# Attention outputs repacked by DMA to dense tiles, softmax sums inverted as 128x64 after a trip over DRAM, two matmuls a block in the output projection, tail pieces set back

## The chip, the cores and the metric

One Trainium2 chip, one core of it. The metric is device time in microseconds (us) of one execution. Engines are PE (TensorE), DVE (VectorE), ACT (ScalarE), POOL (GpSimd) and SP (SyncE); each runs its own instructions in order and waits on semaphores. SP issues nearly all DMAs, one after the other.

## What is computed

```python
x = x + tanh(g_xattn) * attention(layernorm(x), ctx)     # 8 batches, 512 tokens, 256 wide
x = x + tanh(g_ffn) * experts(layernorm(x))              # top 1 of 8 experts, 256 -> 1024 -> 256
def attention(x, mem):                                   # 16 heads of 16
    q = x @ Wq; k, v = split(concat(mem, x) @ Wkv)       # 1024 keys, causal over the last 512
    return softmax(q k^T / 4) v @ Wout + bout
```

## The kernel before

The kernel runs four blocks after each other: `setup` (constants, gates folded into Wout), `project` (queries, keys, values of all batches, written to DRAM as bf16 parts), `attend` (attention, layer norm, routing, rows scattered to DRAM sorted by expert) and `experts` (40 tiles of 128 sorted rows).

`attend` goes over 8 batches b of 4 quads q; a quad is 4 heads, and takes 16 steps u, so a place in a batch is written (q, u). The order of every engine is written out by hand. Steps 0 to 3 of a quad are key blocks 0 and 1 (group g = 0), and so on to g = 3. At each step PE makes key scores for ACT, which takes their exp (L943), and row scores one or two quads ahead for DVE, which takes row maxima (`maxima`, L683). PE multiplies exps and values into `psO` (L1016): rows 32h to 32h+15 hold head h's output, rows 32h+16 to 32h+31 its softmax sums, in the band of four rows that belongs to the quad. PE holds two banks `psA` for rows and three `psS` for columns, so it soon waits for a DVE or an ACT that lags.

What becomes of `psO` (names touched by the change): at u = 2 of the next quad ACT copies it to `raw[q]` (L951). POOL adds the four raw tiles to `lsum` (`gather`, L630), so that each quad's band holds its sums. In the next batch's quad 0 DVE inverts `lsum` in four pieces of 128x128 at steps 4, 5, 7, 8 and spreads each quad's inverse over 32 rows by four shuffles into `hT` (`sums`, L698, L707, steps 10, 11, 13, 14); POOL multiplies (`divide`, L636) into `ot[q]`. The projection `project_out` (L1026) takes four fp32 matmuls for each of 4 blocks of 128 tokens, as only 16 of each 32 rows in `ot` are used; `wout` has the same gaps and holds the bias in a row of sums, where sum times inverse is one. The work of the finished batch b-1 is called its tail. It is cut into pieces that lie at places of batch b: `TAIL_ROW` for pieces on PE that end in `psA` (0 to 3 are the projections), `TAIL_COL` for those that end in `psS`, `TAIL_DVE` for DVE's 22. ACT's `normal` (L924) makes the normalised rows at (2, 2) and (2, 3).

SP's order in a quad (`body` in `attend`): `load_stack` (12 DMAs, L119), `load_v` (L125), in q < 2 half of an expert's W2 to `stage` (L594), in q = 3 the residual rows (L565), then `send_shift` (L570), which waits for ACT's copy of the shifts at u = 11 (L956). Batch 0 has no tail. Batches 1 to 7 hold the tails of 0 to 6; the tail of batch 7 runs by itself after the loop, beside the loading and splitting of the expert weights W1: `load_w1` (SP, L401, loads 0 to 3 of 2 MB each, loads 2 and 3 behind `w1_lo[0]` and `w1_lo[1]`), `high_w1` (ACT, L407), `low_w1` (DVE for parts 0, 2, 3 and POOL for part 1, L413). POOL's order there is gather, divide, low_w1 of part 1, rstd, scatter. ACT's is the copy of `psO`, high_w1 of parts 0, 1, 2, normal, two copies of `hT`, high_w1 of part 3, the copy to `redT` (L919), gates.

Of the kernel before, what the change touches and what calls it, by code (L numbers as in the profile page):

```python
# [20 lines left out]
SN = DH // QUADS  # L21
# [107 lines left out]
def project(nc, c, ar, x, ctx, wq, wkv, parts_d, v_d):  # L129

    with ExitStack() as s:
# [46 lines left out]
        with nc.Block() as block:  # L178
# [39 lines left out]
            def _(pool):  # L218
# [79 lines left out]
            def _(act):  # L298
# [21 lines left out]
                def body(i, p, last):  # L320
# [12 lines left out]
                    if isinstance(i, int) and i == 0:  # L333
                        act.wait_ge(ones_set, (1 + QUADS) * (p + 1))
# [81 lines left out]
def attend(nc, c, ar, x, w1, b1, w2, parts_d, v_d, rows_d):  # L416
# [7 lines left out]
    with ExitStack() as s:  # L424
# [47 lines left out]
        ge, gs = (a[0:1, 0:TILES * E].rearrange("p (t e) -> p t e", e=E) for a in (lsum, osb))  # L472
        b1n = osb[0:E * FC, 0:P]
# [17 lines left out]
        o_out, l_out, l_inv, r_out, ot_done = (sem(n) for n in ("o_out", "l_out", "l_inv", "r_out", "ot_done"))  # L491
        raw = [osb] + ot[1:]
# [29 lines left out]
        TAIL_ROW = {(1, 2): 0, (1, 4): 1, (1, 6): 2, (1, 8): 3, (2, 13): 7, (3, 5): 8}  # L522
        TAIL_COL = {(2, 6): 4, (2, 8): 5, (2, 10): 6}
# [37 lines left out]
        with nc.Block() as block:  # L561
            @block.sync
            def _(sp):
# [8 lines left out]

                sp.dma_start(b1n, b1.rearrange("e (c p) -> (e c) p", p=P)).then_inc(bias_in, 16)
# [43 lines left out]
            def _(pool):  # L617
# [53 lines left out]
                gather(B - 1, QUADS - 1)  # L671
# [7 lines left out]
            def _(dve):  # L679
# [13 lines left out]
                def sums(tb, part):  # L693

                    if part < 4:
                        dve.wait_ge(l_out, (QUADS - 1) * (tb + 1))
                        piece = lsum[:, part * P:(part + 1) * P]
                        ins = dve.reciprocal(piece, piece)  # L698
                        if part == 3:
                            ins.then_inc(l_inv, 1)  # L700
                    else:
                        q = part - 4
                        dve.wait_ge(l_inv, tb + 1)
                        if q >= 2:
                            dve.wait_ge(ot_done, QUADS * tb + q - 1)
                        dve.sem_inc(passed_dve, 1)
                        dve.stream_shuffle(hT[:, q % 2, :], lsum[:],  # L707
                                           [DH + SN * q + k % SN for k in range(32)]).then_inc(r_out, 1)

# [11 lines left out]
                def tail(tb, b, kind, name):  # L721
# [6 lines left out]
                    def x1(n):  # L728
                        if n == 0:
                            dve.wait_ge(x_in, 16 * tb + 16)  # L730
# [91 lines left out]
                TAIL_DVE = ((1, 2), (1, 4), (1, 6), (1, 8), (1, 9), (1, 9), (1, 10), (1, 11), (1, 12), (1, 13), (1, 15), (2, 13),  # L822
                            (2, 14), (2, 15), (3, 0), (3, 1), (3, 2), (3, 3), (3, 4), (3, 5), (3, 6), (3, 7))
                SUMS = {4: 0, 5: 1, 7: 2, 8: 3, 10: 4, 11: 5, 13: 6, 14: 7}

                def body(b, first, last):
# [3 lines left out]
                    for q in range(QUADS):  # L830
                        for u in range(16):
# [9 lines left out]
                            if q == 0 and u in SUMS and not first:  # L841
                                sums(b - 1, SUMS[u])
# [48 lines left out]
                for part in range(8):  # L891
                    sums(B - 1, part)
# [626 lines left out]
```

## Time and profile before

| | |
|---|---|
| median of 3 runs | 1320.26 us (1319.96 to 1320.64) |
| profiled execution, its own time | 1319.6 us |
| its span, first to last instruction | 1317.9 us |
| PE busy | 1184.6 us (90%) |
| DVE, ACT, POOL busy | 872.5, 718.7, 296.7 us |
| mean granted PE clock | 0.956 |
| setup and `project` | 0 to about 201 us |
| `attend`, start and batch 0 | about 201 to 325 us |
| batches 1 to 7 | about 325 to 1017 us |
| last tail and W1 | about 1017 to 1074 us |
| `experts` | about 1074 to 1318 us |

Times are read from the span's start. Idle time of an engine counts only where the engine that sets the end waits for it. A quad's length is read between two of ACT's copies at u = 11. A granted clock of 1.00 is 2.4 GHz, 0.50 is 1.2 GHz.

### The profile page before, as it was taken

What the parts mean: (1) busy time and instruction counts of PE and PEld (TensorE: products, weight loads), DVE (VectorE), ACT (ScalarE), POOL (GpSimd) and SP (SyncE); (2) the same over time, 40 slices, a digit from 0 to 9 for tenths busy, and PEclk for the clock granted to TensorE, in tenths of its full rate; (3) what the DMA queues carried; (4) which work ended last, traced back from release to release, by engine and by line L of the source; (5) the groups of instructions that cost most, each with busy time, mean ns of one, the idle gap of its engine ahead of it and who ended that gap; (6) DMA issues with size and microseconds to landing.
All of it is one profiled execution on the core that took longest, in us unless ns stands there. A gap on an engine that the chain in (4) does not pass through costs nothing. (4 is left out here: it accounts for less than half of the span.)

```text
span 1317.9 us, 29188 instructions
## 1 busy us (share of the span) xinstructions
PE 1184.6 (90%) x9266; PEld 677.4 (51%) x9267; DVE 872.5 (66%) x1493; ACT 718.7 (55%) x1585; POOL 296.7 (23%) x275
## 2 busy tenths in 40 slices
PE   3998987999999999999999999999998429999997
PEld 1655552443544544444534444444442318999997
DVE  7443327778768768768768867867861636666765
ACT  1554550767567567566566566666666514444443
POOL 5433330001202202202202202202202421111111
PEclk9999995999999999999999999999999659999999
DMA  3599951747438437437536635634401646666663
GB/s 128 218 296 261 353 233 53 129 68 125 70 62 142 73 54 123 98 54 120 101 53 109 113 53 105 117 53 96 76 2 57 232 157 229 237 227 230 224 232 112
DMA packets 85381, 180.36 MB, mean 137 GB/s; under 512 B 11534, under 2 KB 52177, under 8 KB 79058
## 3 DMA queue, kind: packets, MB, share of 16 engines
q1 hardware_dynamic: 81874, 171.24, 52.2%
q0 software_dynamic: 3456, 8.46, 1.8%
q8 instruction: 29, 0.48, 0.1%
q14 instruction: 22, 0.18, 0.1%
HBM read 91.36 MB, written 46.35 MB: 104 GB/s over the span
## 5 line engine op out<-in xcount | busy, mean ns | idle before, releaser
L683 DVE TENSOR_REDUCE nm<-psA 128x1 f32<-128x640 f32 (+3 forms) x512 | 510.8, 1017 | 156.5 <-PE psA L987 153.6
L943 ACT ACTIVATE wide<-psS 128x512 f32<-128x512 f32 (+1 forms) x896 | 451.3, 573 | 245.2 <-PE psS L1007 126.4
L1004 PE MATMUL psS<-W 104*128 104x512 bf16 (+3 forms) x1024 | 298.7, 347 | 25.0 <-ACT wide L943 23.8
L1016 PE MATMUL psO<-wide,W 128*32 128x512 f32 (+3 forms) x2048 | 229.3, 532 | 0.0
L1004 PEld LDWEIGHTS psS<-W 104*128 104x128 bf16 x1024 | 92.4, 98 | 241.3 <-ACT wide L943 183.3
L985 PE MATMUL psA<-W 96*128 96x512 bf16 x512 | 201.8, 394 | 12.2 <-PEq L178 7.5
L986 PE MATMUL psA<-W 96*128 96x128 bf16 (+3 forms) x512 | 157.3, 307 | 0.0
L1344 ACT ACTIVATE g<-fH,b1T 128x128 f32<-128x128 f32 x320 | 91.5, 369 | 117.7 <-PE fH L1433 112.3
L1433 PE MATMUL fH<-hh,wide 128*128 128x128 bf16 x1920 | 122.1, 221 | 5.0 <-DVE hh L1370 5.0
L1433 PEld LDWEIGHTS fH<-hh,wide 128*128 128x128 bf16 x1920 | 115.2, 99 | 7.4 <-issue 5.7
L987 PE MATMUL psA<-mask_q,identb 128*128 128x128 bf16 x512 | 115.1, 225 | 0.0
L1444 PE MATMUL fY<-W,gh 128*128 x640 | 111.3, 273 | 0.4
L1007 PE MATMUL psS<-mask_k,identb 128*128 128x128 bf16 x512 | 99.2, 220 | 0.0
L278 DVE SCALAR_TENSOR_TENSOR rest<-psQ,part 128x512 f32<-128x512 f32 x48 | 32.0, 682 | 88.8 <-ACT part L311 82.6
L1444 PE MATMUL fY<-W,gl 128*128 x320 | 87.2, 273 | 0.0
L1324 POOL DMA_INDIRECT out_dram<-res,ids x40 | 39.5, 988 | 204.1 <-DVE res L1394 202.4
L987 PEld LDWEIGHTS psA<-mask_q,identb 128*128 128x128 bf16 x512 | 50.7, 99 | 66.5 <-issue 8.5
L630 POOL TENSOR_TENSOR lsum<-lsum,ot 128x512 f32<-128x512 f32 x16 | 20.2, 1265 | 285.6 <-ACT ot L951 278.9
L242 POOL TENSOR_TENSOR part<-rest,part 128x512 bf16<-128x512 f32 x48 | 55.9, 1168 | 100.9 <-ACT part L318 100.3
L1026 PE MATMUL psA<-wout,ot 128*128 128x256 f32 x256 | 64.8, 400 | 15.1 <-POOL ot L636 11.5
L985 PEld LDWEIGHTS psA<-W 96*128 96x128 bf16 x512 | 50.4, 98 | 45.7 <-DVE nm L683 13.9
L1016 PEld LDWEIGHTS psO<-wide,W 128*32 128x32 f32 x2048 | 43.8, 108 | 50.1 <-issue 32.0
(167 smaller groups left out, 1384.2 us busy)
## 6 DMA issues: line engine op xcount, KB each, us to landing
wide<-W SPq DMA_DIRECT2D x40, 1024.0 KB
W<-qk_parts SPq DMA_DIRECT2D x192, 128.0 KB, 5.2
qk_parts<-part SPq DMA_DIRECT2D x16, 1152.0 KB, 5.4
v_quads<-vs SPq DMA_DIRECT2D x8, 2048.0 KB, 7.6
W<-v_quads SPq DMA_DIRECT2D x32, 512.0 KB, 6.9
W<-qk_parts SPq DMA_DIRECT2D x192, 64.0 KB, 4.6
stage<-in_L_ffn_w_dram SPq DMA_DIRECT2D x16, 512.0 KB, 7.6
wide<-in_L_ffn_w_dram SPq DMA_DIRECT2D x4, 2048.0 KB, 7.8
```

Source lines behind the costliest of these rows:

```text
L683: dve.tensor_reduce(nm[q % 2][:, i, h:h + 1], ps[:, 0:TM + (i + 1) * P], AX.X, ALU.max, negate=True).then_inc(row_read, 1)
L943: act.activation(pr[g % 2][:, h, 512 * k:512 * k + width(bank)], psS[cols_r.bank(kind, "exp", q, u, k)][:, 0:width(bank)], ACT.Exp).then_i ...
L985: pe.matmul(ps[:, 0:TM], mine, ks[q][0:SROWS, h, 0:TM], start=True, stop=True)
L986: pe.matmul(ps[:, TM:nk], mine, ks[q][0:SROWS, h, TM:nk], start=True, stop=False)
L987: pe.matmul(ps[:, nk - P:nk], c["identb"][:], c["mask_q"][:], start=False, stop=True).then_inc(row_done, 1)
L1004: ins = pe.matmul(ps[:, at:at + nq], ks[q][0:SROWS + MROWS, h, kb * P:(kb + 1) * P], qs[q][0:SROWS + MROWS, h, q0:T], start=True, stop=not ...
L1007: ins = pe.matmul(ps[:, at:at + P], c["identb"][:], c["mask_k"][:], start=False, stop=True)
L1016: ins = pe.matmul(psO[32 * h:32 * h + 32, q0:T], vq[q][:, kb, h, :], pr[g % 2][:, h, at:at + T - q0], start=kb == 0, stop=kb == KB - 1)
L1026: ins = pe.matmul(ps[:, 0:D], ot[q][:, n * P:(n + 1) * P], c["wout"][:, q, :], start=q == 0, stop=q == QUADS - 1)
L1344: ins = act.activation(g[r % 2][:, f, :], psH[2 * (r % 2) + j][:, k, :], ACT.Gelu, bias=b1T[:, bass.ds(e * FC + f, 1)])
L1433: ins = pe.matmul(psH[2 * p + j][:, k, :], own[p][:, kc, a, f * P:(f + 1) * P], hh[p][:, kc, b, :], start=n == 1, stop=n == 3 * KC)
L1444: ins = pe.matmul(psY[p][:, 0:D], (gl if b else gh)[p][:, f, :], W2[:, bass.ds(at + (f * 2 + a) * D, D)], start=f == 0 and m == 0, stop=f ...
```

## The change

Each quad's `psO` still goes to a raw tile, of which two are left. From there SP moves the four 16-row outputs by DMA to a dense tile `pk[q // 2]` (128 rows of 8 heads) and the four sum rows to DRAM (`repack`: 8 DMAs a quad). `collect` loads a batch's sums as one 128x64 tile, DVE inverts it by one instruction at (0, 12), and `spread` (SP, behind quad 0's `send_shift`) stores the inverse to DRAM, waits, and reads it back by 16 DMAs, each of which repeats one head's row over 16 rows of `hT`. POOL adds the bias to the residual rows and multiplies two tiles instead of four; `gather`, the shuffles and the bias row go. The projection takes two matmuls a block. Tail pieces are set back by one or two steps, ACT's `normal` to (2, 4) and (2, 5). In `setup` Wout comes by one DMA instead of four, in `project` POOL sets each `vs` tile to 1.0 by one memset.

```diff
-SN = DH // QUADS
+CH = 8
+PK = 16 * 2 * HQ
...
-                    pool.memset(vs[p][:], 0.0).then_inc(ones_set, 1)
-                    pool.wait_ge(ones_set, (1 + QUADS) * p + 1)
-                    for q in range(QUADS):
-                        pool.memset(vs[p][:, q, :, :, DH + SN * q:DH + SN * (q + 1)], 1.0).then_inc(ones_set, 1)
-                        pool.wait_ge(ones_set, (1 + QUADS) * p + q + 2)
+                    pool.memset(vs[p][:], 1.0).then_inc(ones_set, 1)
...
-        TAIL_ROW = {(1, 2): 0, (1, 4): 1, (1, 6): 2, (1, 8): 3, (2, 13): 7, (3, 5): 8}
-        TAIL_COL = {(2, 6): 4, (2, 8): 5, (2, 10): 6}
+        TAIL_ROW = {(1, 4): 0, (1, 6): 1, (1, 8): 2, (1, 10): 3, (2, 14): 7, (3, 6): 8}
+        TAIL_COL = {(2, 7): 4, (2, 9): 5, (2, 11): 6}
...
+                def repack(n, q):
+                    sp.wait_ge(o_out, n + 1)
+                    for h in range(HQ):
+                        o, r = 64 * (q % 2) + DH * h, raw[q % 2]
+                        sp.dma_start(pk[q // 2][o:o + DH, :], r[32 * h:32 * h + DH, :]).then_inc(pk_in[q % 2], 16)
+                        sp.dma_start(sums_d[HQ * q + h:HQ * q + h + 1, :], r[32 * h + DH:32 * h + DH + 1, :]).then_inc(pk_in[q % 2], 16)
+
+                def collect(tb):
+                    for p in range(2):
+                        sp.wait_ge(pk_in[p], 2 * PK * (tb + 1))
+                    sp.dma_start(lc[:], sums_d.rearrange("h (c n) -> (h c) n", c=CH)).then_inc(l_in, 16)
+
+                def spread(tb):
+                    sp.wait_ge(l_inv, tb + 1)
+                    sp.dma_start(inv_d.rearrange("h (c n) -> (h c) n", c=CH), li[:]).then_inc(l_st, 16)
+                    sp.wait_ge(l_st, 16 * (tb + 1))
+                    for k in range(KC):
+                        for h in range(P // DH):
+                            o = P // DH * k + h
+                            sp.dma_start(hT[DH * h:DH * (h + 1), k, :], inv_d[o:o + 1, :].to_broadcast([DH, T])).then_inc(r_in, 16)
...
                             load_v(sp, ar, v_d, bn, qn)
+                        if q == 1 and not first:
+                            sp.wait_ge(ot_done, KC * b)
+                        if not (first and q == 0):
+                            repack(n - 1, (q - 1) % QUADS)
+                        if q == 0 and not first:
+                            collect(b - 1)
...
                             send_shift((q + 1) % QUADS, cols_r.count(b, kind, "shift", q))
+                        if q == 0 and not first:
+                            spread(b - 1)
...
                 sp.wait_ge(row_out, 16 * NB * (B - 1))
+                repack(B * QUADS - 1, QUADS - 1)
+                collect(B - 1)
                 for w in range(4):
                     if w >= 2:
                         sp.wait_ge(w1_lo[w - 2], 1)
                     load_w1(sp, c, w1, w, w1_in)
+                    if w == 0:
+                        spread(B - 1)
...
                 def divide(tb):
 
-                    for q in range(QUADS):
-                        pool.wait_ge(r_out, QUADS * tb + q + 1)
-                        pool.tensor_tensor(ot[q][:], raw[q][:], hT[:, q % 2, :], ALU.mult).then_inc(ot_done, 1)
+                    pool.wait_ge(x_in, 16 * (tb + 1))
+                    pool.tensor_tensor(xres[:], xres[:], c["boutb"][:].unsqueeze(1).to_broadcast([P, NB, D]), ALU.add).then_inc(xb_done, 1)
+                    pool.wait_ge(r_in, 16 * (P // DH) * KC * (tb + 1))
+                    for k in range(KC):
+                        pool.tensor_tensor(ot[k][:], pk[k][:], hT[:, k, :], ALU.mult).then_inc(ot_done, 1)
...
+                def inverse_sums(tb):
+
+                    dve.wait_ge(l_in, 16 * (tb + 1))
+                    dve.reciprocal(li[:], lc[:]).then_inc(l_inv, 1)
...
-                SUMS = {4: 0, 5: 1, 7: 2, 8: 3, 10: 4, 11: 5, 13: 6, 14: 7}
...
-                            if q == 0 and u in SUMS and not first:
-                                sums(b - 1, SUMS[u])
+                            if (q, u) == (0, 12) and not first:
+                                inverse_sums(b - 1)
...
-                                    if q == 1 and not first:
-                                        act.wait_ge(ot_done, QUADS * b)
-                                    if q >= 2 and not first:
-                                        act.wait_ge(row_done, rows_r.count(b, kind, "tail", 3))
-                                    act.activation(raw[(q - 1) % QUADS][:], psO[:], ACT.Copy).then_inc(o_out, 1)
+                                    if q == 3 or not first:
+                                        act.wait_ge(pk_in[(q - 1) % 2], PK * (2 * b + (1 if q == 3 else 0 if q > 0 else -1)))
+                                    act.activation(raw[(q - 1) % 2][:], psO[:], ACT.Copy).then_inc(o_out, 1)
...
-                    pe.wait_ge(ot_done, QUADS * tb + QUADS)
+                    pe.wait_ge(ot_done, KC * tb + KC)
...
-                    for q in range(QUADS):
-                        ins = pe.matmul(ps[:, 0:D], ot[q][:, n * P:(n + 1) * P], c["wout"][:, q, :], start=q == 0, stop=q == QUADS - 1)
+                    for k in range(KC):
+                        ins = pe.matmul(ps[:, 0:D], ot[k][:, n * P:(n + 1) * P], c["wout"][:, k, :], start=k == 0, stop=k == KC - 1)
```

## Rows read from the trace of the kernel before

**Rows 1.** Us, busy by engine, clock, DMA share, GB/s; quads 1, 2, 0
```profile
332.95:361.96 29.01, 28.28 (x199) 15.06 (x197) 20.78 (x33) 15.23 (x30) 7.77 (x6) 1.00 0.46 79
361.96:388.27 26.31, 23.97 (x179) 10.32 (x178) 17.83 (x27) 18.43 (x37) 2.53 (x3) 1.00 0.45 67
...
411.43:432.98 21.55, 21.15 (x167) 9.19 (x166) 18.97 (x24) 14.81 (x31) 2.34 (x3) 1.00 0.65 116
```

**Rows 2.** The same view, first of three equal quads of batch 0
```profile
245.95:267.73 21.78, 21.37 (x165) 8.86 (x165) 16.27 (x19) 14.84 (x30) 0.00 (x0) 1.00 0.64 105
```

**Rows 3.** The same view, batch 2's quad from 462.00
```profile
462.00:489.90 27.90, 25.57 (x179) 10.56 (x178) 17.82 (x27) 18.43 (x37) 2.54 (x3) 0.94 0.42 62
```

**Rows 4.** Timeline (start, us, engine, line, out<-in) of PE, quad 1 of batch 2
```profile
441.38 1.94 PE L1026 MATMUL psA<-wout,ot 128*128 128x256 f32 x8
443.16 0.60 PE L1004 MATMUL psS<-W 104*128 104x512 bf16 x2
445.56 0.70 PE L1026 MATMUL psA<-wout,ot 128*128 128x256 f32 x2 [0.55 <-DVE nm L683]
```

**Rows 5.** Timeline of PE, start of quad 2, batch 1, idle time in brackets
```profile
372.64 0.39 PE L1004 MATMUL psS<-W 104*128 104x512 bf16 x1 [1.33 <-ACT wide L943]
374.59 0.39 PE L1004 MATMUL psS<-W 104*128 104x512 bf16 x1 [1.01 <-ACT wide L943]
```

**Rows 6.** Timeline of ACT and of DVE at quad 0's step 11 and 12
```profile
432.98 0.59 ACT L956 ACTIVATE mT<-psS 8x512 bf16<-8x512 f32 x1 [1.02 <-PE psS L993]
434.12 1.67 DVE L683 TENSOR_REDUCE nm<-psA 128x1 f32<-128x640 f32 x2
```

**Rows 7.** Groups by line: busy us, mean ns, idle before
```profile
L636 POOL TENSOR_TENSOR ot<-ot,hT 128x512 f32<-128x512 f32 x24 | 30.5, 1272 | 12.4 <-DVE hT L707 12.4
L698 DVE RECIPROCAL lsum<-lsum 128x128 f32<-128x128 f32 x32 | 29.7, 937 | 14.5 <-POOL lsum L630 14.5
```

**Rows 8.** SP's DMA issues, ns min/median/max of one; last, four in the timeline
```profile
L119 SPq DMA_DIRECT2D W<-qk_parts x12: 328/365/377, 436.6 to 441.9; - x12
L570 SPq DMA_DIRECT2D W<-mT x32: 711/746/922, 224.5 to 994.4; - x32
2.59 1.86 SPq L1163 DMA_DIRECT2D wout<-in_L_xattn_Wout_dram  x4
```

**Rows 9.** DMA issues: count, KB each, median us to landing
```profile
osb<-in_L_ffn_b_dram SPq DMA_DIRECT2D x1, 32.0 KB, 2.0
sorted_rows<-pad SPq DMA_DIRECT2D x9, 130.0 KB, 1.8
W<-v_quads SPq DMA_DIRECT2D x32, 512.0 KB, 6.9
```

**Rows 10.** Busy time and clock while PE resumes in the closing stretch
```profile
1027.00:1035.00 8.00, 5.79 (x14) 4.62 (x15) 5.36 (x3) 6.01 (x2) 2.16 (x2) 0.50 0.43 161
```

**Rows 11.** Timeline of SP, `load_v` in quad 0 of batch 2
```profile
421.15 0.36 SPq L125 DMA_DIRECT2D W<-v_quads  x1
```

**Rows 12.** Timeline of SP, ACT and POOL in the closing stretch
```profile
1017.80 25.57 SPq L401 DMA_DIRECT2D wide<-in_L_ffn_w_dram  x4
1017.81 0.60 ACT L967 ACTIVATE ot<-psO 128x512 f32<-128x512 f32 x1 [0.98 <-PE psO L1016]
1025.78 3.62 ACT L407 ACTIVATE W<-wide 128x4096 bf16<-128x4096 f32 x1 [7.37 <-DMA wide<-in_L_ffn_w_dram]
1035.02 7.96 POOL L413 TENSOR_TENSOR W<-wide,W 128x4096 bf16<-128x4096 f32 x1 [5.87 <-ACT W L407]
1055.32 0.59 ACT L919 ACTIVATE redT<-psS 16x512 f32<-16x512 f32 x1 [0.18 <-PE psS L1042]
```

**Rows 13.** Timeline of DVE and POOL at the start of `project`
```profile
8.74 7.91 DVE L287 COPY W<-sel 8x4096 bf16<-8x4096 bf16 x2 [0.30 <-PEq L1154]
24.77 4.50 DVE L287 COPY W<-sel 8x4096 bf16<-8x4096 bf16 x2
12.28 5.05 POOL L232 MEMSET vs<- 128x128 f32 x4
```

More of the change, by code:

```diff
@@ L333, in body @@
                     if isinstance(i, int) and i == 0:
-                        act.wait_ge(ones_set, (1 + QUADS) * (p + 1))
+                        act.wait_ge(ones_set, p + 1)
                     wait(act, v_st[p], 16 * i)
@@ L413, in low_w1, with attend @@
     return eng.tensor_tensor(lo, t, hi, ALU.subtract)
-def attend(nc, c, ar, x, w1, b1, w2, parts_d, v_d, rows_d):
+def attend(nc, c, ar, x, w1, b1, w2, parts_d, v_d, sums_d, inv_d, rows_d):
     N_M = 2
@@ L436, in attend @@
         mT = [sb(f"mT{p}", [MROWS, T], BF16) for p in range(2)]
-        osb = sb("osb", [P, T], F32)
-        lsum = sb("lsum", [P, T], F32)
-        ot = [sb(f"ot{q}", [P, T], F32) for q in range(QUADS)]
+        raw = [sb(f"raw{p}", [P, T], F32) for p in range(2)]
+        pk = [sb(f"pk{k}", [P, T], F32) for k in range(KC)]
+        ot = [sb(f"ot{k}", [P, T], F32) for k in range(KC)]
+        lc = sb("lc", [P, T // CH], F32)
+        li = sb("li", [P, T // CH], F32)
         xres = sb("xres", [P, NB, D], F32)
@@ L470, in attend @@
         skip = sb("skip", [1, E], F32)
-        ge, gs = (a[0:1, 0:TILES * E].rearrange("p (t e) -> p t e", e=E) for a in (lsum, osb))
-        b1n = osb[0:E * FC, 0:P]
+        ge, gs = (a[0:1, 0:TILES * E].rearrange("p (t e) -> p t e", e=E) for a in raw)
+        b1n = raw[1][0:E * FC, 0:P]
         te = sb("te", [1, TILES], F32)
@@ L490, in attend @@
         shift_made, shift_in = sem("shift_made"), sem("shift_in")
-        o_out, l_out, l_inv, r_out, ot_done = (sem(n) for n in ("o_out", "l_out", "l_inv", "r_out", "ot_done"))
-        raw = [osb] + ot[1:]
+        pk_in = [sem(f"pk_in{p}") for p in range(2)]
+        o_out, l_inv, r_in, ot_done, xb_done = (sem(n) for n in ("o_out", "l_inv", "r_in", "ot_done", "xb_done"))
+        l_in, l_st = sem("l_in"), sem("l_st")
         x_in = sem("xres_in")
@@ L691, in shift @@
                     dve.tensor_tensor(mp[:, :, 1, :], nm[q % 2][:], mp[:, :, 0, :], ALU.subtract).then_inc(shift_made, 1)
[L693 to L708, printed above, removed]
+                def inverse_sums(tb):
+                    dve.wait_ge(l_in, 16 * (tb + 1))
+                    dve.reciprocal(li[:], lc[:]).then_inc(l_inv, 1)
                 dve.memset(ones[:], 1.0)
@@ L729, in x1 @@
                         if n == 0:
[L730 removed]
+                            dve.wait_ge(xb_done, tb + 1)
                         dve.wait_ge(row_done, rows_r.count(b, kind, name, n))
@@ L890, in _ @@
                 iterate(dve, body)
-                for part in range(8):
-                    sums(B - 1, part)
+                inverse_sums(B - 1)
                 parts = tail(B - 1, B - 1, END, "end")
@@ L957, in body @@
                                 if not first:
-                                    if (q, u) in ((2, 2), (2, 3)):
-                                        normal(b - 1, u - 2)
+                                    if (q, u) in ((2, 4), (2, 5)):
+                                        normal(b - 1, u - 4)
                                     if (q, u) in TAIL_COL:
                                         tail_copy(b - 1, b, kind, "tail", TAIL_COL[q, u])
-                                    if (q, u) == (3, 0):
+                                    if (q, u) == (3, 1):
                                         gates(b - 1)
@@ L966, in _ @@
                 act.wait_ge(pv_done, 4 * B * QUADS)
-                act.activation(raw[QUADS - 1][:], psO[:], ACT.Copy).then_inc(o_out, 1)
+                act.wait_ge(pk_in[1], PK * (2 * B - 1))
+                act.activation(raw[1][:], psO[:], ACT.Copy).then_inc(o_out, 1)
                 for w in range(3):
@@ L1151, in setup @@
         sel_set = sem("sel_set")
-        load, wload, cleared, built, ints_set, tanh_done, step, norm_done, scaled, tr = (
-            sem(n) for n in ("g_load", "w_load", "cleared", "built", "ints_set", "tanh_done", "step", "wg_norm", "scaled", "wg_tr"))
+        load, wload, built, ints_set, tanh_done, step, norm_done, scaled, tr = (
+            sem(n) for n in ("g_load", "w_load", "built", "ints_set", "tanh_done", "step", "wg_norm", "scaled", "wg_tr"))
         with nc.Block() as block:
@@ L1160, in _ @@
                 sp.dma_start(c["wred"][:], w_red.rearrange("(k p) n -> p k n", p=P)).then_inc(load, 16)
-                sp.wait_ge(cleared, 1)
-                for h in range(HQ):
-                    sp.dma_start(c["wout"][32 * h:32 * h + DH, :, :],
-                                 wout.rearrange("(q h d) n -> h d q n", q=QUADS, h=HQ)[h]).then_inc(wload, 16)
-                sp.dma_start(c["wout"][DH:DH + 1, 0, :], bout.rearrange("(a n) -> a n", a=1)).then_inc(wload, 16)
-                sp.wait_ge(wload, 16 * (HQ + 1))
+                sp.dma_start(c["wout"][:], wout.rearrange("(k p) n -> p k n", p=P)).then_inc(wload, 16)
+                sp.dma_start(c["boutb"][:], bout.rearrange("(a n) -> a n", a=1).to_broadcast([P, D])).then_inc(wload, 16)
+                sp.wait_ge(wload, 32)
                 sp.wait_ge(load, 64)
@@ L1228, in _ @@
                 dve.tensor_copy(c["tgf"][:], tg[:, 1:2])
-                dve.wait_ge(wload, 16 * (HQ + 1))
+                dve.wait_ge(wload, 32)
+                dve.tensor_scalar(c["boutb"][:], c["boutb"][:], tg[:, 0:1], None, ALU.mult)
                 dve.tensor_scalar(c["wout"][:].rearrange("p q n -> p (q n)"), c["wout"][:].rearrange("p q n -> p (q n)"),
@@ L1474, in build @@
     v_d = nc.dram_tensor("v_quads", (B, P, QUADS * KB * HQ * 32), F32, kind="Internal").ap()
+    sums_d = nc.dram_tensor("sums", (HEADS, T), F32, kind="Internal").ap()
+    inv_d = nc.dram_tensor("inv_sums", (HEADS, T), F32, kind="Internal").ap()
     rows_d = nc.dram_tensor("sorted_rows", (DUMMY + P, ROW), F32, kind="Internal").ap()
```

18 lines of the change are left out of this document (4 added, 14 removed).

## The prediction

> **What bounds the kernel now.** I read the page first, whose busy times stand in the table: PE leads. They are averages, so I cut the span into stretches by the view of windows. Batches 1 to 7 repeat. In them PE is busy 28.3 of 29.0 us in quad 1, while DVE has 20.8 and ACT 15.2 [rows 1]. Batch 0, which has no tail, shows a bare quad: 21.78 us, PE 21.37 [rows 2]. So what PE is spared in quad 1 is worth its time, and what PE waits for there is paid in full. Quad 0 holds the inversions and shuffles on DVE, yet takes 21.55 us, no more than the bare quad [rows 1, 2]: DVE's work there lies beside PE's and is worth nothing. Quad 2 is 4.5 us longer than bare, of which PE idles 1.33 + 1.01 us for ACT, held by its copy of `psO` and by `normal` [rows 1, 5]. The last tail has no PE work around it; there the timeline is a chain over SP, ACT and POOL, and each of its steps counts.
>
> **The projection.** Four matmuls a block hold PE from 441.38 to 443.16, 1.78 us [rows 4]. Half of that, four times a batch, is 3.6 us gained per batch. The view of quad 1 agrees that this is on the path: it is 7.2 us longer than bare, and four times 1.78 is 7.1 [rows 1, 2].
>
> **The set-back pieces.** `normal` at (2, 4) and (2, 5) falls in steps where PE also multiplies values, so ACT can catch up. Of 2.34 us idle I take 1.4 as gained; the bounds are 0 and 2.3. In three of the seven batches PE's clock drops to 1.2 GHz just behind these idle times: such a quad (the row is one of three alike) takes 27.90 us against 26.31 [rows 1, 3], so a dip costs 1.6 us. If the idle time goes, so may the dips: 3 x 1.6 over 7 batches, 0.7 per batch (bounds 0 and 0.7). All gains: 3.6 + 1.4 + 0.7 = 5.7 us per batch, 3.6 to 6.6.
>
> **The round trip of the inverse.** It starts at (0, 12) and must end before PE's projection at (1, 4). I work it out in batch 2, where step (0, 11) of ACT is at 432.98. DVE does the maxima of (0, 12) and (0, 13) from 434.12 [rows 6]; with no shuffle ahead, the first ends by about 434.45. The inversion has half the elements of one that took 0.94 [rows 7], 0.5 us: 434.95. SP has sent the shift and waits. It stores the inverse: no row is that transfer; a store of 130 KB from SBUF lands in 1.8 us, a load of 32 KB in 2.0 [rows 9]. Issued 435.05, landed 436.85. Then come 16 DMAs from one queue. Four issues took 1.86 us, 0.465 each with the gap; issues in the loop have a median of 0.365; the smallest is 0.328, with a gap of 0.04 that makes 0.37. A repeated source as in `send_shift` took 0.746, so 0.79 [rows 8]. The transfer is 16 rows out of DRAM, as in the four, so I take 0.45 and keep 0.37 and 0.79 as ends. The last issue starts at 436.95 + 15 x 0.45 = 443.7 and lands 2.0 later, 445.7. POOL's two products are 1.27 each [rows 7], so `ot_done` comes at 448.4. The bias addition (twice the elements of a product, 2.5 us) is done by then, hidden in the wait for the DMAs; without that cover it would add its 2.5.
>
> PE reaches (1, 4) when? Before, at 445.56 with 0.55 idle and 1.78 for the projection at (1, 2), which is gone: 443.2 [rows 4]. So PE stands for 5.2 us in each of 7 batches. With 0.37 (and 1.8 to land) it is 3.7, with 0.79 it is 10.3. Behind it in PE's queue stand all scores and values, so ACT and DVE run dry too; nothing hides this.
>
> PE then resumes at the lower clock. In the closing stretch it resumes after a long idle time inside the window 1027 to 1035, and works 5.8 us there at 0.50 [rows 10]: a loss of 2.9. The short dips cost 1.6. I take 2.2. The Trainium skill has the same in "TensorE: Matmul & The Clock Gate", What's actually happening: an idle window puts the engine back to half clock. By that rule a wait this long meets the lower clock in every batch, not in some; the dips of before agree in kind.
>
> Per batch: 5.2 + 2.2 - 5.7 = +1.7 us (bounds 3.7 + 1.6 - 6.6 = -1.3, and 10.3 + 2.9 - 3.6 = +9.6). Times 7: +12, from -9 to +67.
>
> **SP's queue otherwise.** In quad 0 `repack` (8 issues, 3.3 us) goes behind `load_v`, its data behind 512 KB that are issued at 421.15 [rows 11] and land in 6.9 us [rows 9], at 428; `collect` adds 2.0: the sums are there at 430 to 431, DVE asks for them at 434.5. The cover is 3.5 us. The W2 half comes 7 us later than before; POOL needs it in quad 1. Quad 1's `load_stack` starts some 7 us late, behind the 16 issues; its data are needed a quad later. Then SP waits for `ot_done`, repacks (3.3 us) and is back before (1, 11), where the shift is due. ACT's wait for `pk_in` asks for a repack of a quad ago. All at nothing.
>
> **The last tail.** Copy of `psO` done at 1018.4 [rows 12]. Repack: 4 x 0.45 + 4 x 0.37 = 3.3, last landed at 1023.2. Collect 2.0: 1025.3. Load 0 of W1 is issued behind it at 1023.7, not 1017.8. Inverse ready 1025.8, store issued 1025.9, but load 0's 2 MB are ahead of it in the queue and took 8.0 us from issue (1017.80 to 1025.78 [rows 12]): until 1031.7, so the store lands at 1032. Sixteen issues, 7.2 us: load 1 is issued at 1039.3. It lands at 1047.3, ACT's high part takes 3.62 and POOL's low part 7.96 [rows 12]: 1059.0. Only then may load 3 be issued; it lands at 1067.0, ACT 3.62, and `redT` begins at 1070.8, where it began at 1055.32 [rows 12]. That is +15.5 us. The shorter projection (4 to 5 us of PE) lies beside W1's loads and gives nothing. If the store did not stay behind load 0, it would land at 1027.7 and all would come 4.2 earlier, +11.3; with 0.79 an issue +21. The Trainium skill, "DMA: Bandwidth & Descriptors", Queues, rings and completion order, says that each DMA engine consumes a ring's descriptors in order: by it +15.5 holds, against +11.3 without. No row of before has a small store behind a large load.
>
> **The start.** DVE's first two copies took 7.91 us beside POOL's memsets, the next two 4.50; the small memsets that go are 5.05 us long [rows 13]. The loss of 3.4 shrinks with the overlap to about 1.5: 1.9 us gained ahead of everything in `project` (bounds 0 and 2.5). The DMAs spared in `setup` save some 0.1.
>
> **Sum.** 12 + 15.5 - 2 = +25.5 on the profiled execution's 1319.6 (span 1317.9 and 1.7 around it): 1345; the median of the runs is 0.7 above it: 1346.
>
> **Rivals.**
> - *The inverse is in time* and PE never stands at (1, 4). Seven times -5.7, +15.5, -2: 1293. For it: every step would have to be about a third shorter than its row. Against: the trip needs 13.9 us from (0, 12) to `ot_done` and has 8.7. Faster than before needs stall and dip together under 3.8 us a batch; the lowest bounds give 5.3, so the gains must also be at their highest. 0.07.
> - *Issues cost what `send_shift` costs.* Stall 10.3, dip 2.9, end +21: 7 x 7.5 + 21 - 2 = +71: 1391. For it: the source is repeated, as there. Against: the other issues lie near 0.4. 0.12.
> - *Sums late at (0, 12).* DVE stands with maxima behind it, PE with two banks soon after, and the inverse is later too. If the queue of quad 0 is 5 us slower than worked out, 1.5 us are exposed, 7 x 1.5 more and a dip each (1.6): 1368. 0.06.
> - *The projection isn't on the path*, so quad 1 doesn't shorten by itself: 25 more, 1371. Against: PE's 28.3 of 29.0. 0.05.
>
> **How the numbers follow.** The forecast has 0.70; its own range is 1325 to 1370 (spacing 0.37 to 0.6, end +11 to +18). What a measurement can tell from no change is about 0.2%, 2.6 us. Faster by more needs the first rival or all lower bounds: 0.08; within: 0.03; slower 0.89. The range of 8 in 10 leaves out the first rival and most of the second: 1326 to 1376.
>
> **What would show it.** Quad 1's length of 29.0 should be about 25 plus the stall; PE's L1026 group shows half the matmuls and a wait for POOL's product once a batch, of 4 to 6 us, with the clock at 0.5 behind it. In the last tail ACT's first high part begins near 1031 less what the start saves, moved with the batches, and the second 16 us behind it. `normal` should leave under 1 us of PE idle time. I am wrong if the 16 DMAs are issued or land much faster than one every 0.37 us, or if ring order or a wait I cost at nothing holds SP.

## The result, and the profile after

| | before | after |
|---|---|---|
| median of the runs compared | 1320.11 us (4 runs) | 1346.39 us (4 runs, 1343.93 to 1347.39) |
| ratio after/before | | 1.0197, interval 1.018 to 1.0215 |
| span of the profiled execution | 1317.9 us | 1345.4 us |
| mean granted PE clock | 0.956 | 0.937 |
| `attend`, start and batch 0, to (0, 11) of batch 1 | 201.8 to 332.95 us | 201.0 to 332.41 us |
| from there to the last copy of `psO` | 684.9 us | 697.2 us |
| from that copy to the copy to `redT` | 37.5 us | 52.2 us |

The change costs 26.3 us. The boundaries say where, read in the two profiled executions, which lie 27.5 us apart: 12.3 us in the seven batches, 14.7 in the last tail, 0.8 in the routing behind `redT` (19.4 to 20.2 us), less some 0.5 at the start. Busy times fell meanwhile: PE from 1184.6 to 1167.6 us, DVE from 872.5 to 829.7. The kernel got less to do and takes longer, so I read waits.

The windows of one batch come first: batch 2, cut at ACT's copies at u = 11 into quads 1, 2, 3 and 0, and then 3.5 us of its quad 1. Columns as in [rows 1].

```profile
435.62:467.16 31.54, 26.89 (x183) 12.85 (x182) 18.44 (x24) 15.17 (x30) 5.58 (x4) 0.89 0.52 94
467.16:491.12 23.96, 22.62 (x173) 10.12 (x172) 18.83 (x30) 17.53 (x37) 4.41 (x4) 1.00 0.48 78
491.12:516.40 25.28, 24.32 (x187) 10.60 (x186) 18.06 (x36) 15.63 (x33) 2.71 (x3) 1.00 0.59 106
516.40:537.95 21.55, 21.15 (x167) 9.19 (x166) 16.27 (x18) 14.81 (x30) 3.63 (x3) 1.00 0.67 125
450.00:453.50 3.50, 3.15 (x8) 1.78 (x9) 0.42 (x1) 0.62 (x2) 3.23 (x3) 0.50 1.11 115
```

Quad 1 went from 29.0 to 31.5 us [rows 1], although PE is busy 26.9 us there for 28.3. The clock is 0.89 over the quad, because it stands at 0.50 for 6.8 of the 31.5 us, and the last row lies inside that stretch. Quads 2 and 3 together take 49.24 us where they took 49.47, and 51.0 in the batches with a dip in the clock [rows 1, 3]. Quad 0 stays at 21.55 us [rows 1], with 2.7 us less on DVE.

The timelines of SP, DVE, POOL and PE in the same batch show what PE waits for. In each row: start, length, engine, line, and in brackets the idle time before it and what ended it.

```profile
436.24 0.82 SPq L570 DMA_DIRECT2D W<-mT  x1
437.58 0.34 SPq L587 DMA_DIRECT2D inv_sums<-li  x1
439.04 7.26 SPq L592 DMA_DIRECT2D hT<-inv_sums  x16
...
437.01 0.54 DVE L720 RECIPROCAL li<-lc 128x64 f32<-128x64 f32 x1
...
447.74 2.48 POOL L664 TENSOR_TENSOR ot<-pk,hT 128x512 f32<-128x512 f32 x2 [27.21 <-DMA hT<-inv_sums]
...
450.35 2.07 PE L1034 MATMUL psA<-wout,ot 128*128 128x256 f32 x4 [4.29 <-POOL ot L664]
...
456.15 1.08 PE L1034 MATMUL psA<-wout,ot 128*128 128x256 f32 x4
```

This is the round trip. The shift goes out at 436.24; DVE inverts at 437.01; the store of the inverse is issued at 437.58 and has landed when the first of 16 DMAs is issued at 439.04. The sixteen take 7.26 us, 0.454 each. POOL multiplies from 447.74, and PE, which came to (1, 4) at 446.06, stands 4.29 us. Counted from (0, 11) of the batch, PE arrives after 10.4 us (forecast 10.2) and is served after 14.7 (15.4). It then needs 2.07 us for a projection that takes 1.08 two steps later. `L1034` among the costliest groups gives the sum over the kernel:

```profile
L1034 PE MATMUL psA<-wout,ot 128*128 128x256 f32 x128 | 42.8, 471 | 58.0 <-POOL ot L664 58.0
```

58.0 us of idle time in eight waits, the longest 25.4 in the last tail, where no PE work is at hand. The other seven are 32.6 us, 4.66 a batch: 4.3 to 4.4 in batches 2 to 6, 5.25 in batch 1 and 5.66 in batch 7. In the kernel before the same group waited for POOL once, in the last tail.

The last tail, timelines of SP, then ACT, then POOL [rows 12 are the same of before]:

```profile
1035.71 0.44 SPq L398 DMA_DIRECT2D wide<-in_L_ffn_w_dram  x1
1037.58 0.33 SPq L587 DMA_DIRECT2D inv_sums<-li  x1
1043.64 7.26 SPq L592 DMA_DIRECT2D hT<-inv_sums  x16
1050.94 1.02 SPq L398 DMA_DIRECT2D wide<-in_L_ffn_w_dram  x2
...
1029.58 0.60 ACT L975 ACTIVATE raw<-psO 128x512 f32<-128x512 f32 x1 [0.98 <-PE psO L1024]
1043.47 3.62 ACT L404 ACTIVATE W<-wide 128x4096 bf16<-128x4096 f32 x1 [13.29 <-DMA wide<-in_L_ffn_w_dram]
1058.69 3.62 ACT L404 ACTIVATE W<-wide 128x4096 bf16<-128x4096 f32 x1 [11.61 <-DMA wide<-in_L_ffn_w_dram]
...
1081.76 0.57 ACT L928 ACTIVATE redT<-psS 16x512 f32<-16x512 f32 x1
...
1052.36 2.48 POOL L664 TENSOR_TENSOR ot<-pk,hT 128x512 f32<-128x512 f32 x2 [22.81 <-DMA hT<-inv_sums]
1062.39 7.94 POOL L410 TENSOR_TENSOR W<-wide,W 128x4096 bf16<-128x4096 f32 x1 [7.54 <-ACT W L404]
```

Load 0 is issued at 1035.71, the store of the inverse at 1037.58; the sixteen DMAs wait for the store until 1043.64, just as load 0 lands (ACT starts on it at 1043.47). That 32 KB store took 6.0 us. In the loop the same store landed in 1.4. Load 1 goes out behind the sixteen, the low part of W1 on POOL begins 27.4 us later than before, though the copy of `psO` is only 11.8 later, load 3 waits for it, and `redT` follows at 1081.76.

At the start of `project`, DVE and POOL:

```profile
8.04 7.82 DVE L284 COPY W<-sel 8x4096 bf16<-8x4096 bf16 x2 [0.30 <-PEq L1162]
...
23.99 4.49 DVE L284 COPY W<-sel 8x4096 bf16<-8x4096 bf16 x2
...
8.00 3.52 POOL L230 MEMSET vs<- 128x4096 f32 x1 [1.67 <-POOLq L1162]
```

The two copies take 7.82 us, as before (7.91 [rows 13]), though POOL's small memsets are gone. The same stretch of before, POOL's first and second small memset and DVE's second copy, tells why:

```profile
12.28 2.23 POOL L232 MEMSET vs<- 128x128 f32 x1
...
14.57 2.23 POOL L232 MEMSET vs<- 128x128 f32 x1
...
14.28 2.37 DVE L287 COPY W<-sel 8x4096 bf16<-8x4096 bf16 x1
...
16.86 0.47 POOL L232 MEMSET vs<- 128x128 f32 x2
```

The first small memset ends at 14.51, as DVE's first copy ends (14.36 at the latest), the second at 16.80, as DVE's second copy ends (16.65); the last two take 0.47 us together. The 5.05 us of [rows 13] were POOL waiting for DVE, not DVE slowed by POOL.

### The profile page after: what moved, and what is told of

It reads as the page before. It is cut to its first block and busy times, and to the rows that moved or that the text cites. A ratio compares the mean times of both kernels' runs of the same rounds, so it can differ in the third digit from the quotient of the medians.

```text
span 1345.4 us, 29141 instructions
## 1 busy us (share of the span) xinstructions
PE 1167.6 (87%) x9138; PEld 657.3 (49%) x9139; DVE 829.7 (62%) x1405; ACT 716.4 (53%) x1585; POOL 258.7 (19%) x235
## 5 line engine op out<-in xcount | busy, mean ns | idle before, releaser
L1012 PE MATMUL psS<-W 104*128 104x512 bf16 (+3 forms) x1024 | 303.9, 349 | 21.2 <-ACT wide L952 19.2
L1034 PE MATMUL psA<-wout,ot 128*128 128x256 f32 x128 | 42.8, 471 | 58.0 <-POOL ot L664 58.0
L670 POOL DMA_INDIRECT sorted_rows<-row,slots x32 | 35.6, 1114 | 261.9 <-DVE slots L824 254.6
```

The source lines that it names most:

```text
L1012: ins = pe.matmul(ps[:, at:at + nq], ks[q][0:SROWS + MROWS, h, kb * P:(kb + 1) * P], qs[q][0:SROWS + MROWS, h, q0:T], start=True, stop=not ...
```

## The experiments

Each ran beside the kernel before; `late4`, `spread8`, `places` and `w1act` share one set of its runs (median 1319.09 us), the other four another (1319.16 us). Places and lines are those of the kernel after unless said.

**Is it the wait at (1, 4)?** `late4` puts the projections where the inverse is sure to be there, four steps or a quarter of a quad later, with DVE's pieces behind them.

```diff
-        TAIL_ROW = {(1, 4): 0, (1, 6): 1, (1, 8): 2, (1, 10): 3, (2, 14): 7, (3, 6): 8}
+        TAIL_ROW = {(1, 8): 0, (1, 10): 1, (1, 12): 2, (1, 14): 3, (2, 14): 7, (3, 6): 8}
```

> Changed kernel, the four projections and DVE's pieces behind them set back by four more steps, to (1, 8) to (1, 14). Theory A, the round trip of the inverse sets PE's wait: a place some 5.5 us later covers the 4.3 us wait, the 6.8 us of half clock behind it go too (2.3 us of work), so 7 x 6.6 = 46 us less, about 1300 us. Rival B, the loop is long because of where the other pieces lie or because SP's loads come late: the wait moves to another place and the time stays within 5 us of 1346.

Measured: 1308.18 us (1307.72 to 1309.02), ratio 0.9918 (0.9901 to 0.9934). Its group of the projection among the costliest:

```profile
L1034 PE MATMUL psA<-wout,ot 128*128 128x256 f32 x128 | 35.9, 409 | 25.6 <-POOL ot L664 25.6
```

Its batch 2 in windows, quads 1 and 2:

```profile
426.92:451.69 24.77, 23.14 (x175) 10.65 (x174) 19.29 (x21) 14.96 (x31) 5.60 (x4) 1.00 0.65 111
451.69:478.19 26.50, 24.87 (x181) 11.45 (x180) 19.41 (x32) 17.69 (x37) 4.41 (x4) 1.00 0.46 79
```

All that is left of the wait is the one in the last tail, the clock is full, and the batches take 98.1 us or less where they took 102.3. So it was the stall with the clock behind it that turned the gain of the change into a loss: batches 1 to 7 are 25.6 us shorter than before the change. The total is 8 us above what I expected, 5.4 us a batch gained for 6.6. With the pieces bunched up, DVE's maxima hold PE for 1.23 us in quad 1 (batch 2; batch 4 has no such wait and a quad 1 of 23.4 us) and ACT holds it for 0.29 us more in quad 2, which I had priced at little.

**Is it the number of issues?** `spread8` fetches a head of either half of `hT` by one DMA: 8 DMAs of 16x2x512 for 16 of 16x512, the bytes the same.

```diff
-                    for k in range(KC):
-                        for h in range(P // DH):
-                            o = P // DH * k + h
-                            sp.dma_start(hT[DH * h:DH * (h + 1), k, :], inv_d[o:o + 1, :].to_broadcast([DH, T])).then_inc(r_in, 16)
+                    for h in range(P // DH):
+                        sp.dma_start(hT[DH * h:DH * (h + 1), :, :],
+                                     inv_d.rearrange("(k h) n -> h k n", k=KC)[h:h + 1].to_broadcast([DH, KC, T])).then_inc(r_in, 16)
```

> Changed kernel, the inverse is read back by 8 DMAs of 16 x 2 x 512 elements instead of 16 of 16 x 512; the bytes stay. Theory A, SP's issue of one DMA every 0.45 us sets the length of the trip: 8 x 0.45 = 3.6 us less in each batch, the wait at (1, 4) falls from 4.3 to about 0.7 us; with the clock still dropping 25 us less, without it 41 us less, and 4 us less in the last tail: 1301 to 1317 us. Rival B, the landing of the 512 KB sets it: under 5 us less, over 1341.

Measured: 1316.63 us (1311.51 to 1318.89), ratio 0.9978 (0.9965 to 0.9992). SP's issues and PE at (1, 4) in batch 2:

```profile
430.77 0.34 SPq L587 DMA_DIRECT2D inv_sums<-li  x1
432.24 3.60 SPq L590 DMA_DIRECT2D hT<-inv_sums  x8
...
440.45 2.02 PE L1033 MATMUL psA<-wout,ot 128*128 128x256 f32 x4 [1.19 <-POOL ot L663]
```

Eight issues take 3.60 us, half of 7.26: the time goes by the issue, not by the bytes. The wait falls from 4.29 to 1.19 us, where I expected 0.7. The clock still drops behind it, but for 3.4 us instead of 6.8 (0.94 over a quad of 28.1 us). Batches 1 to 7 are 24.5 us shorter than in the kernel after and the last tail 2.3, by eight DMAs less in a trip. Of the 31.8 us between the two profiled spans that leaves 3.2 ahead of (0, 11) of batch 1 and 1.7 behind `redT`, where the edit changes nothing.

**The places alone.** `places` is the kernel before with only `TAIL_ROW`, `TAIL_COL`, DVE's pieces, `normal` and the gates set back as in the change.

```diff
-        TAIL_ROW = {(1, 2): 0, (1, 4): 1, (1, 6): 2, (1, 8): 3, (2, 13): 7, (3, 5): 8}
-        TAIL_COL = {(2, 6): 4, (2, 8): 5, (2, 10): 6}
+        TAIL_ROW = {(1, 4): 0, (1, 6): 1, (1, 8): 2, (1, 10): 3, (2, 14): 7, (3, 6): 8}
+        TAIL_COL = {(2, 7): 4, (2, 9): 5, (2, 11): 6}
...
-                                    if (q, u) in ((2, 2), (2, 3)):
-                                        normal(b - 1, u - 2)
+                                    if (q, u) in ((2, 4), (2, 5)):
+                                        normal(b - 1, u - 4)
```

> Kernel before with the change's places of tail pieces alone (projections from (1, 4), normal at (2, 4) and (2, 5), the rest one or two steps later). The prediction's term, 1.4 us of PE idle time and 0.7 us of clock dips per batch: 7 x 2.1 = 15 us less, 1305. By the trace of the changed kernel, where quads 2 and 3 together are only 0.2 us shorter than in a batch without a dip: 7 x 0.2 and three dips of 1.6, 6 us less, 1314. Rival, the places only move idle time around: 1320.

Measured: 1312.86 us (1312.1 to 1313.96), ratio 0.9949 (0.9933 to 0.9966): a gain of 6.2 us. Its quads 2 and 3 of batch 2 in windows:

```profile
463.31:487.26 23.95, 22.61 (x173) 10.10 (x172) 18.29 (x30) 17.53 (x36) 2.54 (x3) 1.00 0.48 73
487.26:512.98 25.72, 24.33 (x187) 10.59 (x186) 19.37 (x36) 15.64 (x33) 7.09 (x6) 1.00 0.54 98
```

The timeline of PE in that quad 3:

```profile
505.12 0.39 PE L985 MATMUL psA<-W 96*128 96x512 bf16 x1 [0.99 <-DVE nm L683]
```

Quad 2 lost its idle time (23.95 us for 26.31 [rows 1]), but quad 3 grew by 2.6 to 25.72, where PE now waits 0.99 us for DVE's maxima. The two quads take 49.67 us where they took 49.47 without a dip and 51.0 with one [rows 3]. So the set-back pieces moved work and a wait from one quad to the next, and what they gained is that the clock stayed up: batches 2, 4 and 6 are 1.3 us shorter each, 1, 3 and 5 are 0.3 longer, and batch 7 is 2.9 shorter. Before, PE's clock stood at 0.50 for 3.4 us once in each of batches 2, 4 and 6 and twice in batch 7 (from 980.5 and from 1004); in `places` it never does in the seven batches.

**The projection alone.** `half` is the kernel before with two of the four matmuls of each block left out (those of quads 2 and 3), so its output is not the reference's.

```diff
-                    for q in range(QUADS):
-                        ins = pe.matmul(ps[:, 0:D], ot[q][:, n * P:(n + 1) * P], c["wout"][:, q, :], start=q == 0, stop=q == QUADS - 1)
+                    for q in range(2):
+                        ins = pe.matmul(ps[:, 0:D], ot[q][:, n * P:(n + 1) * P], c["wout"][:, q, :], start=q == 0, stop=q == 1)
```

> Kernel before with two of the four matmuls of each projection left out (quads 2 and 3 and so half of the attention's output missing); all else stays. The prediction's term: 0.89 us a block, 3.6 us a batch, 7 batches: quad 1 from 29.0 to about 25.4 us, 25 us less, about 1294. Rival, DVE or ACT holds quad 1 as soon as PE is spared: less than 15 us gained.

Measured: 1294.32 us (1292.92 to 1296.68), ratio 0.9812 (0.9797 to 0.9827). Its quad 1 of batch 2:

```profile
428.82:454.41 25.59, 24.85 (x183) 11.89 (x182) 20.61 (x33) 15.23 (x30) 7.77 (x6) 1.00 0.51 88
```

3.43 us less than 29.02. Seven times that is 24.0, and the seven batches are 24.1 us shorter. The projection was on the path, at nearly its full length.

**The last tail: two queues.** `w1act` lets ACT issue loads 0 and 1 of W1 on its own DMA queue, right behind its copy of `psO`, so that SP's queue holds only the trip.

```diff
-                for w in range(4):
-                    if w >= 2:
-                        sp.wait_ge(w1_lo[w - 2], 1)
+                spread(B - 1)
+                for w in range(2, 4):
+                    sp.wait_ge(w1_lo[w - 2], 1)
                     load_w1(sp, c, w1, w, w1_in)
-                    if w == 0:
-                        spread(B - 1)
...
+                for w in range(2):
+                    load_w1(act, c, w1, w, w1_in)
```

> Changed kernel, loads 0 and 1 of W1 are issued by ACT on its own queue after its last copy of psO, not by SP behind the repack. Theory A, the last tail is longer because the store of the inverse waits behind load 0 and load 1 behind the 16 issues: about 10 us less (POOL's low part of W1 starts behind its products at about 1052 instead of 1062), 1336 us. Rival B, the small DMAs of the trip are held by 4 MB on the other queue as well: less than 3 us gained, or slower.

Measured: 1341.98 us (1340.57 to 1344.05), ratio 1.0176 (1.0157 to 1.0195). SP in its last tail:

```profile
1032.07 0.43 SPq L578 DMA_DIRECT2D sums<-raw  x1
1037.27 0.35 SPq L583 DMA_DIRECT2D lc<-sums  x1
1042.56 0.35 SPq L587 DMA_DIRECT2D inv_sums<-li  x1
```

The loads land early (ACT's first high part starts at 1036.91), but now the steps of the trip that lie beside the 4 MB on the other queue are slow. The last sums leave at 1032.07 and are there only at 1037.27, when `lc` is loaded; that and the inversion last until 1042.56, where the same stretch took 2.3 us in the kernel after (1035.32 to 1037.58). The store of the inverse goes out when both loads have landed (ACT starts on the second at 1041.80), and the sixteen follow it at 1044.02, 1.5 us later as in the loop. The products of POOL come 25.0 us behind the copy of `psO`, for 22.8 in the kernel after, and the copy to `redT` is 47.7 us behind it, for 52.2, since load 1 is there early and POOL's low part follows its products at once. The gain of 4.4 us is less than half of what I expected: a queue of its own does not keep a small DMA clear of a large one.

**The last tail: one queue, other order.** `storefirst` keeps all on SP and issues the store of the inverse ahead of load 0.

```diff
-                def spread(tb):
+                def spread(tb, between=None):
...
                     sp.dma_start(inv_d.rearrange("h (c n) -> (h c) n", c=CH), li[:]).then_inc(l_st, 16)
+                    if between:
+                        between()
...
-                for w in range(4):
+                spread(B - 1, lambda: load_w1(sp, c, w1, 0, w1_in))
+                for w in range(1, 4):
...
-                    if w == 0:
-                        spread(B - 1)
```

> Changed kernel; in the last tail alone SP issues load 0 of W1 right after the store of the inverse, not before it. Theory A, the store took 6 us because load 0 was ahead of it in SP's queue: it lands in 1.4 us as in the loop, the 16 issues and load 1 come some 4 us earlier, 4 us less: 1342. Rival B, SP's queue is not in order, the store waits for something else: its landing stays at 6 us, no change.

Measured: 1342.22 us (1341.73 to 1342.45), ratio 1.0172 (1.0157 to 1.0188). SP in its last tail:

```profile
1036.13 0.35 SPq L587 DMA_DIRECT2D inv_sums<-li  x1
1036.52 0.43 SPq L398 DMA_DIRECT2D wide<-in_L_ffn_w_dram  x1
1037.61 7.25 SPq L594 DMA_DIRECT2D hT<-inv_sums  x16
```

With nothing large ahead of it the store lands in 1.4 us, the sixteen start at 1037.61, and the copy to `redT` comes 48.4 us behind the copy of `psO`, against 52.2. That is 3.8 us, for the 4.2 between my two cases of the last tail. What remains, 10.9 us above before, lies in the trip, and there is one collision beside it, whose share no run shows: DVE and POOL in the same stretch,

```profile
1048.40 5.27 DVE L410 TENSOR_TENSOR W<-wide,W 128x4096 bf16<-128x4096 f32 x1 [12.30 <-ACT W L404]
...
1049.34 5.45 POOL L665 TENSOR_TENSOR ot<-pk,hT 128x512 f32<-128x512 f32 x1
```

are DVE's low part of W1, begun during POOL's first product (1048.12, 1.26 us), and POOL's second product. That takes 5.45 us and ends 1.1 us behind DVE's; in the kernel after the two take 2.48 together.

**The memsets at the start.** `memlater` moves the first of POOL's two large memsets behind the first `rstd`, where the second already stands.

```diff
-                for p in range(2):
-                    pool.memset(vs[p][:], 1.0).then_inc(ones_set, 1)
-                    if p == 0:
-                        rstd(0)
+                rstd(0)
+                for p in range(2):
+                    pool.memset(vs[p][:], 1.0).then_inc(ones_set, 1)
```

> Changed kernel; POOL's first memset of vs comes after the first rstd, not before it. By single rows DVE's first copy took 5.62 us in both kernels, beside the memset of 3.52 us, and the next three 2.3 us. Theory A, the large memset alone holds that copy: copy at 2.3 us, the first transposes of normalised rows 3 us earlier, 1343 us. Rival B, the first copy is slow of itself: it stays at 5.6, no change.

Measured: 1347.06 us (1345.17 to 1350.76), ratio 1.0214 (1.0197 to 1.0231), no gain. DVE, then POOL:

```profile
7.99 4.50 DVE L283 COPY W<-sel 8x4096 bf16<-8x4096 bf16 x2 [0.30 <-PEq L1161]
...
16.44 7.91 DVE L264 TENSOR_SCALAR xc<-xc,mv,rs 128x256 f32<-128x256 f32 x4 [1.68 <-POOL rs L227]
...
16.29 6.96 POOL L231 MEMSET vs<- 128x4096 f32 x2
```

Away from the memset the two copies take 4.50 us. The normalisation (four instructions) that now lies beside the memsets takes 7.91 instead of 4.46 us, and all is given back. The 4.46 us of the kernel after hold a wait too. The view of the line, ns min/median/max of one, in the kernel after and then in `memlater`:

```profile
L265 DVE TENSOR_SCALAR xc<-xc,mv,rs x32: 395/404/3500, 19.5 to 166.9; 128x256 f32<-128x256 f32 x32
L264 DVE TENSOR_SCALAR xc<-xc,mv,rs x32: 395/402/6951, 16.4 to 166.8; 128x256 f32<-128x256 f32 x32
```

One normalisation takes 0.40 us. The one beside the second large memset takes 3.50 us in the kernels before and after, and the one beside both takes 6.95 in `memlater`. So DVE is held for about 3.5 us by each large memset that it meets, wherever that lies, and moving one only changes which instruction pays. The Trainium skill has a rule for this in "SBUF — State Buffer", SBUF: two separate sides: GpSimd shares a pair of ports with those DVE instructions that work in a two-port mode, and, where the GpSimd instruction itself reads SBUF, with those that read two inputs from it; whichever starts first keeps the pair to its end while the other blocks. The trace agrees for the 3.52 us memset: a copy begun with it took 5.62 us, the others 2.3; the small ones, begun second, were held by DVE's copies, and POOL's product in `storefirst` by DVE's product of two tiles.

**A version that is faster.** `best` joins projections two steps later, from (1, 6), with DVE's pieces behind them, eight DMAs, the store ahead of load 0, and the edit of `memlater`, which had gained nothing by itself.

```diff
-        TAIL_ROW = {(1, 4): 0, (1, 6): 1, (1, 8): 2, (1, 10): 3, (2, 14): 7, (3, 6): 8}
+        TAIL_ROW = {(1, 6): 0, (1, 8): 1, (1, 10): 2, (1, 12): 3, (2, 14): 7, (3, 6): 8}
...
+                    for h in range(P // DH):
+                        sp.dma_start(hT[DH * h:DH * (h + 1), :, :],
...
+                spread(B - 1, lambda: load_w1(sp, c, w1, 0, w1_in))
```

> Changed kernel with projections from (1, 6) instead of (1, 4), 8 DMAs for the inverse, load 0 of W1 behind the store, the memset behind the first rstd. If the terms add: no wait and no clock dip in quad 1 (27.2 - 2.3 = 24.9 us and quad 2 at 24.0 to 25), batches near 96 us, the tail 7 us shorter, the start 3 us: 1346 - 7 x 6.4 - 7 - 3 = 1291 us. Rival, room is short for the pieces set back once more, as in the run with four steps, where a batch took 97 to 98 us: 1300 us.

Measured: 1293.56 us (1292.73 to 1294.53, 5 runs), ratio 0.9806 (0.9793 to 0.982). Batch 2, quads 1 and 2:

```profile
426.07:450.36 24.29, 23.89 (x179) 11.31 (x178) 17.96 (x22) 15.06 (x30) 5.60 (x4) 1.00 0.65 122
450.36:475.24 24.88, 23.73 (x177) 10.63 (x176) 19.27 (x31) 17.57 (x36) 4.41 (x4) 1.00 0.49 75
```

PE is busy 23.9 of 24.3 us in quad 1, with no wait for POOL and no dip, and a batch takes 96.0 us, as expected. The last tail is still 10.6 us longer than before (48.1 us for 37.5), 4.1 shorter than in the kernel after where I expected 7.

## Why the prediction came out, and which steps did not

The time was forecast as 1346 and measured 1346.4, by 26.3 us above before where I had 25.5. The agreement is partly luck: some terms were off and their errors cancel.

- *Projection*, −3.6 a batch. Measured −3.43 (`half`). It was on the path; the rival that it isn't is excluded.
- *Stall at (1, 4)*, 5.2. Measured 4.29 in batch 2 and 4.66 in the mean. My own terms add up to 448.2 and a stall of 5.0; the 448.4 of the prediction is 0.2 too late. The issues went as taken, 0.454 us for 0.45 (in batch 1 the sixteen took 8.17 us instead of 7.26). The transfers of 32 KB were shorter than the rows I had: 1.4 us for the store (taken 1.8), 1.6 for `lc` and 1.8 for `hT` (taken 2.0). The rival with 0.79 an issue is excluded; that price belongs to `send_shift` alone (0.82 here).
- *Clock behind the stall*, 2.2. In every batch, as forecast. In batch 2 the clock is 0.50 from 447.83 to 454.66, 6.8 us. Of these 2.5 lie inside the wait, which leaves 4.3 us of work at half speed, a loss of 2.2. The Trainium skill, "TensorE: Matmul & The Clock Gate", What's actually happening, says that an idle window puts the engine back to half clock. That a wait of this length does so every time was my inference; the trace agrees, as the clock fell in all seven batches. The stretch hangs on the wait: the shorter waits of `spread8`, 1.16 to 1.30 us in batches 2 to 6, cost 3.4 us at 0.50 each.
- *Set-back pieces*, −1.4. This step failed. The idle time of PE in quad 2 did fall, from 1.33 + 1.01 to 0.36 + 0.90 us, which is still above the 1 us that I gave as the sign. But quads 2 and 3 together gained 0.2 here and lost 0.2 in `places`. Work moved into quad 3, where PE is now busy 24.3 us for 22.5, and waits for DVE's maxima came up there, 0.56 us here and 0.99 in `places`. I counted idle time of one quad and didn't ask where the pieces arrive.
- *Dips of before*, −0.7. Right in size for the three that I counted, 1.6 us each. I had misread their number: batch 7 had two more, and gained 2.9 us in `places`, where they are gone.
- *Seven batches*, +12. Measured +12.3. The terms as measured in batch 2 are 4.29 − 0.55 (a wait for DVE that stood there before) + 2.2 − 3.43 = 2.5 in quad 1, as the windows have it, and −0.2 in quads 2 and 3: 2.3 a batch, or 0.7 where the kernel before had a dip. Measured are 2.4 in batches 3 and 5, 0.7 to 0.8 in 2, 4 and 6, 3.2 in batch 1 with its longer wait and 2.1 in batch 7. Here errors cancel: a stall 0.9 smaller, and 0.55 us of idle time that I took out of PE's arrival and did not count as gained, against a gain of `normal` 1.2 smaller. The rival in which PE never stands was priced at 1293; `late4`, where it doesn't, took 1308.2, and `best`, with a shorter last tail, 1293.6.
- *SP's queue otherwise*, nothing. The sums were there at 437.01, and DVE went from one maxima to the inversion without idle time. Quad 0 kept 21.55 us. The rival of late sums is excluded.
- *Last tail*, +15.5. Measured 14.7, and 0.8 more behind `redT`, where the clock was down (0.50, and the eight matmuls of the logits took 1.87 us for 1.05). The order within one ring decided between +15.5 and +11.3: the store waited for load 0, and `storefirst`, which changes only that order, took back 3.8. By the Trainium skill's rule that each DMA engine consumes a ring's descriptors in order ("DMA: Bandwidth & Descriptors", Queues, rings and completion order) +15.5 was to be expected against +11.3; the trace agrees. The same section says that a DMA engine takes turns between queues, a packet of each. In `w1act` such turns did not keep the small DMAs clear of the 4 MB: it took 5.2 us from the last `sums` issue to the issue of `lc`, for 1.4 in the kernel after.
- *Start*, −2. The mechanism failed, and the size is unsure. (0, 11) of batch 1 came 0.5 us earlier in this pair. Kernels with the same start as after lie 3.2 us apart there (329.2 to 332.4, five traces, mean 330.7), those with the start of before at 332.2 to 333.9 (three traces, mean 333.0), so some 2 us may be real. They don't come from the small memsets: I had laid the 3.4 us that DVE loses to all memsets and shrunk them with the overlap, but they belong to the large memset, which stays, and the small ones were the ones that waited. DVE's first copy starts at 8.04 to 8.08 us for 8.40 to 8.74, behind a `setup` with fewer DMAs, so 0.3 to 0.7 us lie there, where I had 0.1. Where the rest comes from stays open.

What stays open: how much of the last tail's remaining 10.6 us in `best` the collision of DVE and POOL makes (the products take 6.66 us there too), since no run keeps the two apart; whether the sixteen transfers could be issued faster from two engines, which wasn't tried; and whether `project` is shorter by more than `setup` gives, and why.

## What to carry to other kernels

A round trip by DMA is priced in issues and landings, one after the other; halve the issues or use the result later before judging the work it saves. Here the same change costs 26 us as it was made, gains 11 with the projections four steps later (`late4`), 2.5 with half the issues (`spread8`), and 26 with both, two steps later, and the store ahead of load 0 (`best`). Here an idle time of PE of 4.3 us cost another 2.2 us in the clock behind it; one of 1.2 us brought the clock down (`spread8`) or did not (`late4`, quad 1). Work that is set back has to be followed to where it arrives. In a stretch that is one chain, a small DMA goes ahead of the large one on its queue, since a second queue didn't protect it here.

## What the runs showed of the hardware

- SP issued the 16-row DMAs out of DRAM every 0.454 us (8 of twice the size every 0.45); repack issues took 0.51 us to 16 rows of SBUF and 0.43 for one row to DRAM.
- A 32 KB store landed in 1.4 us alone, and in 6.0 us behind a 2 MB load issued 1.9 us ahead of it on the same queue.
- A POOL memset of 128x4096 (3.5 us) held the DVE instruction that it met: a copy took 5.62 us for 2.3, one normalisation 3.50 for 0.40, and 6.95 beside two such memsets. The trace counts the wait as busy time. It works the other way too: memsets of 0.24 us (two in 0.47) took 2.23 behind a DVE copy, and a product of 1.27 took 5.45 beside DVE's low part of W1.
